# Rounded weight tensors at four other residues of 512 bytes in a gated attention and expert kernel

## The edit

Gaps of 64, 64, 128 and 128 bytes are put ahead of `w_hi0`, `w_hi1`, `w_lo0` and `w_lo1`, and 128 behind the last. They stand then 64, 128, 256 and 384 bytes behind the residue of before, and everything after them at the same residue as before. Three addresses that are reckoned from the start of the weights are moved along. To make room, a dozen small tables of the sorting move from places of their own into the first raw weight buffer, which holds such tables already.

```diff
@@ -130,8 +130,17 @@
 
         weights = (nc.sbuf_base + 31) // 32 * 32
         w_raw = [sb(f"w_raw{s}", [P, WN]) for s in range(2)]
-        w_hi = [sb(f"w_hi{s}", [P, WN], FP32R) for s in range(2)]
-        w_lo = [sb(f"w_lo{s}", [P, WN], FP32R) for s in range(2)]
+        GAPS = (64, 64, 128, 128, 128)
+
+        def weights_behind(gap, name):
+
+            sb(f"gap_{name}", [P, GAPS[gap] // 4])
+            return sb(name, [P, WN], FP32R)
+
+        w_hi = [weights_behind(s, f"w_hi{s}") for s in range(2)]
+        w_lo = [weights_behind(2 + s, f"w_lo{s}") for s in range(2)]
+        sb("gap_behind", [P, GAPS[4] // 4])
+        w_hi1_at = weights + 3 * WN * 4 + sum(GAPS[:2])
         h = sb("h", [P, D])
         hT_hi = sb("hT_hi", [P, KD, P], FP32R)
         hT_lo_at = (nc.sbuf_base + 31) // 32 * 32
@@ -164,12 +173,12 @@
         h2T_hi0 = at("h2T_hi0", [P, KD * S], FP32R, place[2])
         h2T_lo0 = at("h2T_lo0", [P, KD * S], FP32R, place[3])
         x1_even = at("x1_even", [P, X1B], FP32, place[4])
-        w_lo1 = weights + 5 * WN * 4
+        w_lo1 = weights + 5 * WN * 4 + sum(GAPS[:4])
         hT1_hi = nc.alloc_sbuf_tensor_at("hT1_hi", [P, KD, P], FP32R, offset=w_lo1)
         hT1_lo = nc.alloc_sbuf_tensor_at("hT1_lo", [P, KD, P], FP32R, offset=w_lo1 + KD * P * 4)
 
-        row_words = nc.alloc_sbuf_tensor_at("row_words", [P, 2, 2, D], U16, offset=weights + 3 * WN * 4)
-        row_words_T = nc.alloc_sbuf_tensor_at("row_words_T", [P, 2, 2 * KD, P], U16, offset=weights + 3 * WN * 4 + 8 * D)
+        row_words = nc.alloc_sbuf_tensor_at("row_words", [P, 2, 2, D], U16, offset=w_hi1_at)
+        row_words_T = nc.alloc_sbuf_tensor_at("row_words_T", [P, 2, 2 * KD, P], U16, offset=w_hi1_at + 8 * D)
         hT_joined = [nc.alloc_sbuf_tensor_at("hT_joined0", [P, KD * P], FP32, offset=hT_lo_at),
                      nc.alloc_sbuf_tensor_at("hT_joined1", [P, KD * P], FP32, offset=w_lo1 + KD * P * 4)]
 
@@ -260,7 +269,7 @@
         slot_i = sb("slot_i", [P, TILES], I32)
         slot = sb("slot", [P, TILES])
         ids_i = sb("ids_i", [P, IDC], I32)
-        ids_f = sb("ids_f", [P, IDC])
+        ids_f = table(IDC)
         least = table(E + 1, IDC)
         member = table(E, IDC)
         scan0 = sb("scan0", [P, 1 + E * IDC])
@@ -274,15 +283,15 @@
         shift = sb("shift", [P, E])
         base = sb("base", [P, E])
         ranks = table(E, IDC)
-        rank = sb("rank", [P, IDC])
-        far = sb("far", [P, IDC])
-        rank_i = sb("rank_i", [P, IDC], I32)
-        pslot_i = sb("pslot_i", [P, IDC], I32)
-        pslot = sb("pslot", [P, IDC])
-        own_tile = sb("own_tile", [P, IDC])
+        rank = table(IDC)
+        far = table(IDC)
+        rank_i = table(IDC).bitcast(I32)
+        pslot_i = table(IDC).bitcast(I32)
+        pslot = table(IDC)
+        own_tile = table(IDC)
         jump = table(E, IDC)
-        ahead = sb("ahead", [P, IDC])
-        ptile = sb("ptile", [P, IDC])
+        ahead = table(IDC)
+        ptile = table(IDC)
 
         DIGITS = 2
         tile_hot = w_raw[0][:, 0:IDC * DIGITS * LATER // 2].bitcast(FP16).rearrange("p (c g j) -> p c g j", g=DIGITS, j=LATER)
@@ -293,11 +302,11 @@
         token_i = sb("token_i", [P, IDC], I32)
         token_h = sb("token_h", [P, IDC], FP16)
         col_h = sb("col_h", [P, P], FP16)
-        unused = sb("unused", [P, TILES])
+        unused = table(TILES)
         ended = table(LATER, 2 * E)
         te = sb("te", [P, LATER])
         te_i = sb("te_i", [P, LATER], I32)
-        rows_f = sb("rows_f", [P, TILES])
+        rows_f = table(TILES)
         put_rows = sb("put_rows", [P, TILES], U32)
         get_rows = sb("get_rows", [P, TILES], U32)
         gates_in = sb("gates_in", [1, 2])
```

## What the kernel has to compute

```python
def _L0_xattn_ref(hidden_states, token_ids, Wg, Wu, Wd):      # Wg = Wu = Wd = ctx_2048, E = 4
    tid = jnp.clip(token_ids, 0, VOCAB - 1)
    expert_ids = jnp.minimum(tid // tokens_per_expert, E - 1)
    for e in range(E):
        g = jax.nn.silu(jnp.einsum('bsd,fd->bsf', hidden_states, Wg[e]))
        u = jnp.einsum('bsd,fd->bsf', hidden_states, Wu[e])
        y = jnp.einsum('bsf,df->bsd', g * u, Wd[e])
        out = jnp.where((expert_ids == e)[..., None], y, out)
...
def _L0_ffn_ref(x, gate_W, W1, b1, W2, b2):                   # TOP_K = 2 of 6, D_FF = 352
    gate_probs = jax.nn.softmax(jnp.einsum('bd,ed->be', x.mean(axis=1), gate_W), axis=-1)
    topk_vals, topk_idx = jax.lax.top_k(gate_probs, TOP_K)
    topk_vals = topk_vals / topk_vals.sum(axis=-1, keepdims=True)
    h = jnp.einsum('bsd,bkdf->bksf', x, W1[topk_idx]) + b1[topk_idx][:, :, None, :]
    h = jax.nn.gelu(h, approximate=False)
    eo = jnp.einsum('bksf,bkfd->bksd', h, W2[topk_idx]) + b2[topk_idx][:, :, None, :]
    return jnp.einsum('bk,bksd->bsd', topk_vals, eo)
...
x = x + jnp.tanh(g_xattn[0]) * _L0_xattn_ref(_layernorm(x), itok, ctx, ctx, ctx)     # x is (4, 512, 512)
x = x + jnp.tanh(g_ffn[0]) * _L0_ffn_ref(_layernorm(x), gate_W, W1, b1, W2, b2)
```

## Baseline

| | |
|---|---|
| time, median of 3 runs | 275.96 us (274.96 to 276.07) |
| span of the profiled execution | 274.5 us |
| PE busy | 266.2 us, 97% |
| PE weight loads busy | 217.4 us, 79% |
| DVE busy | 219.9 us, 80% |
| ACT busy | 145.5 us, 53% |
| POOL busy | 91.0 us, 33% |
| granted TensorE clock | full in all 40 slices |

### Its profile

The page is one execution under the profiler, slowest core; times in us unless marked ns, Lnnn a source line. Parts: engine busy times, 40 slices in busy tenths (PEclk is TensorE's granted clock), DMA queues, the critical chain, the costliest instruction groups (busy, mean ns, idle before and its releaser), DMA issues.

```text
span 274.5 us, 4459 instructions
## 1 busy us (share of the span) xinstructions
PE 266.2 (97%) x1352; PEld 217.4 (79%) x1352; DVE 219.9 (80%) x508; ACT 145.5 (53%) x213; POOL 91.0 (33%) x124
## 2 busy tenths in 40 slices
PE   7899999999999999999999898999999999999995
PEld 7788888887888888878788676888778877888783
DVE  8698978889888889778897569989697986788074
ACT  4744333367677767864466133978158953444120
POOL 5466067556665656453242030031101310000000
PEclk9999999999999999999999999999999999999999
DMA  6880035265666977335941625996099903950004
GB/s 190 293 256 32 2 83 172 89 129 145 124 141 155 218 177 148 78 77 159 287 153 40 203 106 155 302 222 223 6 274 210 263 0 107 281 210 0 2 0 153
DMA packets 45282, 40.25 MB, mean 147 GB/s; under 512 B 25256, under 2 KB 33710, under 8 KB 45260
## 3 DMA queue, kind: packets, MB, share of 16 engines
q1 hardware_dynamic: 42048, 29.83, 42.2%
q0 software_dynamic: 3040, 9.98, 12.5%
q10 hardware_dynamic: 172, 0.15, 0.2%
HBM read 25.52 MB, written 9.19 MB: 126 GB/s over the span
## 4 chain that ended last, share of the span: by engine, by line
PE 82%; DVE 6%; DMA 6%; POOL 2%; ACT 2%; issue 1%; SPq 1%; DVEq 0%; POOLq 0%; ACTq 0%
PE bank L1322 36%; PE bank L1296 11%; PE bank L1297 10%; PE bank L1298 10%; PE bank L1313 3%; DMA raw_ctx<-in_ctx 2%; DMA x_scratch<-x_ring,put_rows 2%; PE bank L1374 2%; DMA x_odd<-x_scratch 1%; PE bank L1519 1%; PE bank L1520 1%; PE bank L1304 1%; PE bank L1489 1%; DVE x_even L980 1%; POOL expo L590 1%
## 5 line engine op out<-in xcount | busy, mean ns | idle before, releaser
L1296 PE MATMUL bank<-w_lo,ctx_hi 128*128 128x512 f32 x80 | 31.6, 395 | 0.0
L1298 PE MATMUL bank<-w_hi,ctx_lo 128*128 128x512 f32 x80 | 31.2, 390 | 0.0
L1297 PE MATMUL bank<-w_hi,ctx_hi 128*128 128x512 f32 x80 | 31.2, 389 | 0.0
L1186 ACT ACTIVATE act<-bank,tables 128x512 f32<-128x512 f32 x16 | 11.0, 688 | 32.3 <-PE bank L1298 30.7
L1179 ACT ACTIVATE w_hi<-w_raw 128x512 fp32r<-128x512 f32 (+3 forms) x22 | 21.0, 977 | 7.4 <-DMA w_raw<-in_L_ffn_W 7.4
L1062 ACT ACTIVATE aT_hi<-bank 128x512 fp32r<-128x512 f32 x18 | 10.8, 598 | 24.3 <-PE bank L1313 24.3
L1296 PE MATMUL bank<-ctx_lo,w_hi 128*128 128x512 f32 x60 | 23.6, 393 | 0.0
L1322 PE MATMUL bank<-ctx_hi,hT_hi 128*128 (+1 forms) x80 | 23.4, 414 | 0.1
L1297 PE MATMUL bank<-ctx_hi,w_hi 128*128 128x512 f32 x60 | 23.4, 390 | 0.0
L546 POOL DMA_INDIRECT x_scratch<-x_ring,put_rows x17 | 21.8, 1280 | 4.9 <-POOL x_ring L545 4.7
L1298 PE MATMUL bank<-ctx_hi,w_lo 128*128 128x512 f32 x60 | 23.4, 390 | 0.0
(11 more groups left out here) (236 smaller groups left out, 633.5 us busy)
## 6 DMA issues: line engine op xcount, KB each, us to landing
raw_ctx<-in_ctx SPq DMA_DIRECT2D x4, 1024.0 KB, 8.4
w_raw<-in_L_ffn_W SPq DMA_DIRECT2D x8, 512.0 KB, 4.8
x_even<-x_scratch SPq DMA_DIRECT2D x8, 257.0 KB, 4.8
w_raw<-in_L_ffn_W SPq DMA_DIRECT2D x8, 256.0 KB, 4.1
w_raw<-in_L_ffn_W SPq DMA_DIRECT2D x4, 448.0 KB, 3.6
out<-x_even SPq DMA_DIRECT2D x7, 256.0 KB, 2.4
w_raw<-in_L_ffn_W SPq DMA_DIRECT2D x4, 384.0 KB, 6.0
x_odd<-x_scratch SPq DMA_DIRECT2D x4, 257.0 KB, 3.4
```

What stands on the lines that cost most here:

```text
L1186: sc.activation(act[:, c % 2, :], hid_ps[k % 2][:, :], ACT.Gelu, bias=b1_of(s, c, slice(0, P), chosen[s])).then_inc(gelu_done, 1)
L1296: pe.matmul(dst, s_hi, m_lo, start=first, stop=False)
L1297: pe.matmul(dst, s_hi, m_hi, start=False, stop=False)
L1298: return pe.matmul(dst, s_lo, m_hi, start=False, stop=last)
```

## On the chip

The kernel now needs 0.85% more time.

| | before | after |
|---|---|---|
| time, median | 275.68 us (274.96 to 276.28, 6 runs) | 278.14 us (277.37 to 278.53, 6 runs) |
| ratio | | 1.0085 (95% interval 1.0066 to 1.0105) |
| span of the profiled execution | 274.5 us | 275.8 us |

The changed kernel is slower by 2.5 us; by the interval of the ratio it is 1.8 to 2.9 us. (A ratio in this document is estimated with its interval and is not the quotient of the two medians beside it.) The page of the kernel after shows the same 1352 matmuls, busier by 2.9 us, and the products of the second layer's output 4 to 5 ns longer each (before: 395, 390 and 389 ns for the three lines of 80, in the order in which they stand here). Columns of the last three lines: engine, operation, operands, form, count, busy us, mean ns.

A forecast was written before the change was run, and what follows sets the result against it. TensorE, busy without waits in the last half, was taken as the bound, so only matmul spacing counted. A likeliest change of 0 to -0.7 us, put at -0.2 us, gave 275.8 us, range 272.3 to 278.3.

The forecast's parts named there:

- the sum: Whole kernel: the expected change in time, 0 to -0.7 us in the likeliest case, put at -0.2 us.
- TensorE sets the time of the second layer: Last half of the kernel: TensorE has nothing to wait for, busy all 40 us from 200 to 240 us.
- what a matmul takes beyond its 512 columns at 2.4 GHz: Second layer: 13.4 ns on each of 544 matmuls, at most 7.3 us; half of it as collision gives 272.3 us.
- the cost of a weight load: Second-layer matmuls: the 13.4 ns read as the fixed cost of one weight load per matmul, which placement leaves alone.
- The step that failed: Second layer: 226.7 ns spacing, even with weights stationary or moving, read as fixed cost; only small surpluses looked like contention.
- The way to the other side that was named: Second layer: losing the common residue adds 1.4 us (277.3 us) or 2.9 us; slower by over 0.5% had chance 0.27.
- The small surpluses over 226.7 ns: First layers (229.2 ns) and batch 0 (232 ns): looked like contention; at most 0.7 us to gain in batch 0.
- the first layer touches no shifted tensor: First layers, 24 matmuls in 5.50 us: claimed to touch no shifted tensor, so nothing to gain there.
- the moved tables cost nothing: Small tables in the first raw weight buffer: sizes kept, so VectorE, ScalarE and transfers have the same work.

## Afterwards

### Why the prediction was wrong

The kernel was forecast at 275.8 us, no change with a slight lean to faster, and took 278.14 against 275.68, slower by 2.5 us. The time lies inside the stated range, 272.3 to 278.3, but it moved the other way, and by a way that the sum had at nothing. The cause is the new places of the rounded weights relative to TensorE's other operands. With the same code and all operands 64 bytes further on together the kernel took 275.45 us, with the four weight tensors alone 64 bytes further on 278.02.

- That TensorE sets the time of the second layer, without waits and at full clock, held: the slower matmuls went into the end.
- That what a matmul takes beyond its 512 columns at 2.4 GHz, 13.4 ns, is no collision which the new places would end, held. No placement that was run brought the steady spacing below 226.6 ns. That it is the cost of a weight load no run shows.
- The step that failed is the next one: as the spacing is the same with weights stationary as with weights moving, and hardly changes with the neighbours' work, placement was taken to be worth nothing and the sum put at 0 to -0.7 us. An even spacing at one placement only shows that this placement is regular. It was the good case already, and wherever operands stood 64 bytes apart, or 384 bytes, the matmuls took longer: 229 to 233 ns. The mean step of the second layer went from 227.5 to 232.5 ns, and 4.95 ns (the difference before rounding) times 544 matmuls are 2.7 us.
- The way to the other side that was named, a common residue keeping the reads apart, is what happened as far as the time goes. It was priced at 2.5 ns a matmul from the surplus of the first layer, 1.4 us, or at the 5.3 ns of five matmuls in batch 0, 2.9 us. Measured are 4.9 to 5 ns. It had a chance of 0.27 for slower by over 0.5%, the least of the three, though nothing in the change could bring time except the end of a collision for which there was no sign.
- The small surpluses over 226.7 ns, 229.2 in the first layer and 232 in batch 0, were read as contention, of which 0.7 us could be had. In the last batch such a surplus is the settling after an irregular matmul: from inside a block with narrower weight pieces on, 12 steps took 2.77 us before, and the same 12 took 2.77 us, step by step within 2 ns, with the tables alone moved and with everything 64 bytes further on. In the first layer every other product of turned rows begins with part of the same series, 230, 236, 229, 232, 231 ns and then 227. Whether batch 0's five matmuls are such a case is open, but the new places gained nothing there: they took 1.16 us before and after.
- That the first layer touches no shifted tensor was wrong. The turned rows of every other late tile (`hT1_hi`, `hT1_lo`) lie inside `w_lo1` and moved with it. Twenty-four matmuls took 5.56 us in those tiles instead of 5.48, and the mean step of the layer rose from 229.1 to 230.3 ns, some 0.5 us on 456 matmuls. The products right behind the displaced ones, whose own operands had not moved, rose as well in the changed kernel, from 226.6 to about 230 ns. The layer's mean rose alike (230.2) with all weights 64 bytes on, and not (228.8) where only the high parts moved.
- That the moved tables cost nothing held: with the tables alone moved the kernel took 275.59 us, and the kernel before 275.79 beside it.

The two terms, 2.7 and 0.5 us, make 3.2 us, a little above the 1.8 to 2.9 us of the timed runs. The profiled executions come nearer: the changed kernel's span is 275.8 us, that of the kernel with everything 64 bytes further on 272.8, and of these 3.0 us 0.6 lie ahead of the second layer's first matmul (at 137.17 and 136.56 us) and 2.4 behind it.

Why placement matters to TensorE stays open. Shown is that no transfer and no other engine is needed: over a stretch in which nothing else ran the steps took 226.7 ns before and 230.7 after. Shown too is that it depends on the operands' places to each other and not on their addresses, and that it isn't a matter of each matmul and the weights loaded beside it alone: with only the high parts shifted the output took 233 ns a step, more than the 229 with all four tensors shifted. The steps go in fixed series that settle at 226.7 ns when all operands share a residue and go on when they do not; what in the chip makes the series no run shows.

The Trainium skill, SBUF — State Buffer, section "SBUF: two separate sides", says that among the engines only the port shared by VectorE and GpSimd causes contention and that TensorE never waits on anyone. These runs agree in so far as no other engine's work or transfer is needed, but TensorE's own two operands cost each other 2.6 to 6.7 ns a matmul by placement. The Trainium skill, TensorE: Matmul & The Clock Gate, section "Step-by-step: what each phase is for", tells of two independent read ports, one for each of the two operands. Independent of placement the two reads are not here (226.7 against 233.3 ns), whether at the ports or behind them, and the measurement decides.

### What to carry to other kernels

When a stream of matmuls runs without waits, compare the spacing of its starts with its best stretch before touching the layout: 1,000 matmuls turn 5 ns into 5 us. Keep the stationary and moving operands of fp32r products of this form (512 columns, one 128 by 128 weight load each) at one residue of 512 bytes, high and low parts alike (256 apart was as good here, 64 was not), and after any change of allocation look at those residues again, also of tensors that only lie inside the ones moved. An evenly spaced stream says nothing on what another placement would do; here one run with everything shifted together and one with half of it shifted told absolute from relative places.

### What the runs showed of the hardware

- A difference of 64 bytes between stationary and moving operand cost up to 6.6 ns on a 512-column fp32r matmul (226.7 to 233.3), in steady stretches without any wait. A difference of 256 bytes cost nothing (226.6).
- The cost has a direction: with the stationary operand's residue 64 bytes above the moving one's a matmul took 233 ns, with it 64 bytes below 229 ns, whichever of the two had been shifted. This was seen at 64 bytes only.
- Moving every operand together by 64 bytes cost nothing (275.45 us, ratio 1.000), so neither of the two absolute residues that were run is preferred.
- A high part shifted by 64 bytes slowed the steps of the unshifted low part beside it as well (227.0 to 232.4 ns in the hidden layer of batches 1 to 3), and displaced products slowed the undisplaced ones right behind them (226.6 to about 230 ns in the first layer).
- With all operands at one residue the steps behind an irregular matmul ran through the same series in each kernel that was run (228, 232, 230, 236, 229, 225 ns and on, 230 on average over 12) before they settled at 226.7. What looks like contention with other engines can be this.
